# State-space scan: the end of a sequence is worked off in the step of the next sequence

### What is the reference?

```python
xz = hidden_states @ in_proj_w.T                    # hidden_states: the layernorm of the stream
x, z = jnp.split(xz, 2, axis=-1)                    # 512 features each
x = silu(causal_conv4(x) + conv_b)                  # "u" in the kernel
dt = softplus(x @ dt_w.T + dt_b)                    # 8 heads
Bm, Cm = x @ B_w.T, x @ C_w.T                       # 8 heads x 64 states
A = -jnp.exp(A_log)
def step(h, inp):                                   # over the tokens
    A_bar = jnp.exp(A * dt_t)
    h = A_bar * h + dt_t * B_t * x_t
    y_t = einsum('bhpn,bhn->bhp', h, C_t) + D * x_t
y = layernorm(y, ln_w, ln_b) * silu(z)
output = y @ out_proj_w.T                           # added to the stream
```

### Which lines change?

- The tail of sequence s (layernorm of y, turn, gate, output product, sum with the stream, store) moves into the step of sequence s+1: the turn of y behind the b products, the output product behind the c products. There are three buffers of x in place of two, and x is loaded two sequences ahead.
- B dot C: each head's product contracts its own 64 rows (cT is no longer kept twice with zeros), and the two heads of a pair write different PSUM banks. The product with the old state takes two heads in one matmul, with a state that has zeros in the other head's rows; it uses the ring of banks.
- The sums of log decays: two fp32r matmuls with a split `a` in place of one fp32 matmul. GpSimd makes two triangle tiles in place of one.
- The last b_tok transpose of each sequence is gone.
- Off VectorE: both layernorm applications, the first tap of the convolution, the copy of c and the high part of the gated y go to ScalarE; u times dt goes to GpSimd. Two of four convolutions come ahead of the scan.
- ScalarE copies all four z products out of the ring and applies Silu behind that.

```diff
-        x = sb("x", [P, 2, TT, D])
+        x = sb("x", [P, 3, TT, D])
-        ps_scores = psum("ps_scores", [P, HALF, P])
+        ps_scores = psum("ps_scores", [P, 2, 4, P])
-        ps_y_old = psum("ps_y_old", [P, DI])
...
 GpSimd, step:
                 for i in range(HALVES):
                     c, h = i // 2, i % 2 * HALF
                     wait(pool, log_decay_summed, s, i - 1)
-                    pool.tensor_tensor(a_tri[:, i % 2], triangles[:, 0, :].unsqueeze(1).broadcast_to([P, HALF, P]),
-                                       per_head(a[:, c, h:h + HALF], P), ALU.mult).then_inc(a_tri_done.sem, 1)
+                    for part, tri in ((a_hi, a_tri_hi), (a_lo, a_tri_lo)):
+                        pool.tensor_tensor(tri[:, i % 2], triangles[:, 0, :].unsqueeze(1).broadcast_to([P, HALF, P]),
+                                           per_head(part[:, c, h:h + HALF], P), ALU.mult).then_inc(a_tri_done.sem, 1)
+                    if i == 1:
+                        if not last:
+                            norm(s + 1)
+                        for k in range(TT):
+                            wait_read(pool, ring, *at(s, f"u_tok{k}"))
+                            pool.tensor_tensor(heads(u_dt[:, k, :]), heads(u_tok[:, k, :]), per_head(dt[:, k, :]),
+                                               ALU.mult).then_inc(u_dt_done.sem, 1)
...
 ScalarE, step:
-                for m in range(IB):
-                    take(f"b{m}", bT[:, m, :], ACT.Copy)
+                for m in range(2):
+                    take(at(s, f"b{m}"), bT[:, m, :], ACT.Copy)
+                if s:
+                    y_normalise(s - 1)
+                for m in range(2, IB):
+                    take(at(s, f"b{m}"), bT[:, m, :], ACT.Copy)
+                if s:
+                    y_turned(s - 1)
...
+                for m in range(IB):
+                    if s:
+                        gated_hi(s - 1, m)
+                    take(at(s, f"c{m}"), cT[:, m, :], ACT.Copy)
+                if not last:
+                    normalise(s + 1)
...
                 if not last:
-                    for m in range(IB - 1):
+                    for m in range(IB):
                         silu(s, m)
-                    gates(s, 1 - slot)
-                    silu(s, IB - 1)
-                for f in range(IB):
-                    take(f"y{f}", bT[:, f, :], ACT.Identity, bias=ln_w[:, 1, f:f + 1], scale=ln_w[:, 0, f:f + 1])
+                    for m in range(IB):
+                        take(at(s, f"z{m}"), z[:, 1 - slot, m, :], ACT.Copy)
+                    for m in range(IB):
+                        gate(s, m, 1 - slot)
...
 VectorE, scan:
-                    if i % 2 and not last:
-                        conv(s, i // 2)
+                    if i in (1, 3) and not last:
+                        conv(s, 2 + i // 2)
...
 TensorE, step:
+                from_u(s, "b", bw_hi, bw_lo)
...
+                if s:
+                    y_turn(s - 1)
+                from_u(s, "c", cw_hi, cw_lo)
+                if s:
+                    out_product(s - 1)
+
+                for name, source, chunks in (("u_tok", u, TT), ("b_tok", bT, TT - 1)):
...
 log_decays(i):
-                    pe.matmul(ps_decay[:, i % 2], triangles[:, 1, :], a_tri[:, i % 2], start=True, stop=False)
+                    pe.matmul(ps_decay[:, i % 2], behind[:, :], a_tri_hi[:, i % 2], start=True, stop=False)
+                    pe.matmul(ps_decay[:, i % 2], behind[:, :], a_tri_lo[:, i % 2], start=False, stop=False)
 b_dot_c(i):
                     for n in range(HALF):
-                        r, q, tok = (h + n) % 2, (h + n) // 2, slice(c * P, (c + 1) * P)
-                        mm = pe.matmul(ps_scores[:, n, :], bT[:, q, tok], cT[:, r, q, tok], start=True, stop=True)
+                        q, tok = (h + n) // 2, slice(c * P, (c + 1) * P)
+                        mm = pe.matmul(ps_scores[:, n % 2, n // 2, :], bT[rows(n), q, tok], cT[rows(n), q, tok],
+                                       start=True, stop=True)
 y_from_state(c):
-                    for head in range(H):
-                        mm = pe.matmul(ps_y_old[:, head * HD:(head + 1) * HD], cT[:, head % 2, head // 2, c * P:(c + 1) * P],
-                                       state[:, head // 2, :], start=True, stop=True)
+                    for q in range(H // 2):
+                        mm = pe.matmul(ps[:, ring.bank(*place), q * P:(q + 1) * P], cT[:, q, c * P:(c + 1) * P],
+                                       state[:, q, :, :].rearrange("p r d -> p (r d)"), start=True, stop=True)
```

More of the change, by code:

```diff
@@ L1732, in uses, with at, of_next, of_tail @@
             return [(f"{name}{i}", reader) for i in range(n)]
[L1734 to L1739, removed]
+        ahead = uses("turn", FB, "dve") + uses("u", IB, "act")
+        b_uses, c_uses = uses("b", IB, "act"), uses("c", IB, "act")
+        y_uses, out_uses = uses("y", IB, "act"), uses("out", TT // 2, "dve")
+        tok_uses = uses("u_tok", TT, "act") + uses("b_tok", TT - 1, "act")
+        z_uses, old_uses = uses("z", IB, "act"), uses("y_old", TT - 1, "dve")
+        scan_uses = old_uses + z_uses
+        first = [("first_" + use, reader) for use, reader in b_uses + c_uses + tok_uses + ahead + scan_uses]
+        each = b_uses + y_uses + c_uses + out_uses + tok_uses + ahead + scan_uses
+        closing = ([("last_" + use, reader) for use, reader in y_uses + out_uses])
+        end = b_uses + y_uses + c_uses + out_uses + tok_uses + old_uses + closing
+        ring = Ring(ctx, nc, "ssm_ps", 2, ahead + z_uses + first, each, end, skipped=each)
+        def at(s, use):
+            return (None, "first_" + use, False) if s == 0 else (s, use, s == SEQS - 1)
+        def of_next(s, use):
+            return (None, use, False) if s is None else at(s, use)
+        def of_tail(s, use):
+            return (s, "last_" + use, True) if s == SEQS - 1 else at(s + 1, use)
+        def after(s):
+            return 0 if s is None else s + 1
         consts_in, filled = sem("consts_in"), sem("filled")
@@ L1744, in mamba_phase @@
         a_exp_done, consts_made = sem("a_exp_done"), sem("consts_made")
-        x_in_sem = signal("x_in", 1, unit=16)
-        x_stored = signal("x_stored", 1, credit=2, unit=16)
+        x_in_sems = [signal(f"x_in{i}", 1, unit=16) for i in range(2)]
+        x_stored = signal("x_stored", 1, unit=16)
         alone, alone_pool = sem("waits_of_dve"), sem("waits_of_pool")
@@ L1899, in _, with take, normalise @@
             give_credits(act, [decay_done])
+            def take(place, out, func, **more):
+                wait_filled(act, ring, *place)
+                act.activation(out, ps[:, ring.bank(*place), :], func, **more).then_inc(ring.free["act"], 1)
+            def normalise(s):
+                wait(act, shift_done, s, 1)
+                if s > 1:
+                    wait(act, y_done, s - 2, TT - 1)
+                for t in range(TT):
+                    act.activation(xn[:, t, :], x[:, s % 3, t, :], ACT.Identity, bias=shift[:, t:t + 1],
+                                   scale=rstd[:, t:t + 1]).then_inc(xn_done.sem, 1)
@@ new lines, in y_normalise, with y_turned @@
+            def y_normalise(s):
+                wait(act, y_shift_done, s, 1)
+                for c in range(TT):
+                    act.activation(u_tok[:, c, :], u_tok[:, c, :], ACT.Identity, bias=y_shift[:, c:c + 1],
+                                   scale=y_rstd[:, c:c + 1]).then_inc(yn_done.sem, 1)
+            def y_turned(s):
+                for f in range(IB):
+                    take(of_tail(s, f"y{f}"), u_pad[:, f, PAD:], ACT.Identity, bias=ln_w[:, 1, f:f + 1],
+                         scale=ln_w[:, 0, f:f + 1])
@@ L1930, in _ @@
             pad_in(None)
-            gates(None, 0)
+            for m in range(IB):
+                take(of_next(None, f"z{m}"), z[:, 0, m, :], ACT.Copy)
             for m in range(IB):
                 silu(None, m)
+            for m in range(IB):
+                gate(None, m, 0)
             def step(s, slot, last):
-                def take(use, out, func, **more):
-                    wait_filled(act, ring, s, use, last)
-                    act.activation(out, ps[:, ring.bank(s, use, last), :], func, **more).then_inc(ring.free["act"], 1)
                 wait(act, dt_raw_done, s, 1)
@@ L2017, in u_low, with gated, gated_low, add_out @@
             def u_low(s, m):
-                wait(dve, u_done, 0 if s is None else s + 1, m + 1)
+                wait(dve, u_done, after(s), m + 1)
                 dve.tensor_tensor(u_lo[:, m, :], u[:, m, :], u_hi[:, m, :], ALU.subtract).then_inc(u_split.sem, 1)
-            norm_stats(0, 0)
-            norm_apply(0, 0)
+            def gated(s, f):
+                wait_read(dve, ring, *of_tail(s, f"y{f}"))
+                wait(dve, z_done, s, f + 1)
+                dve.tensor_tensor(u_pad[:, f, PAD:], u_pad[:, f, PAD:], z[:, s % 2, f, :], ALU.mult).then_inc(g_gated.sem, 1)
```

(89 more changed lines are left out.)

315 lines of the change are left out of this document (152 added, 163 removed).

### What does the profiler show before the change?

The page is one execution under the profiler, slowest core; times in us unless marked ns, Lnnn a source line. Parts: engine busy times, 40 slices in busy tenths (PEclk is TensorE's granted clock), DMA queues, the critical chain, the costliest instruction groups (busy, mean ns, idle before and its releaser), DMA issues. The chain is left out here.

```text
span 4356.4 us, 64250 instructions
## 1 busy us (share of the span) xinstructions
PE 3731.9 (86%) x23551; PEld 2939.9 (67%) x23615; DVE 2655.0 (61%) x6203; ACT 1950.6 (45%) x3382; POOL 1772.2 (41%) x1567
## 2 busy tenths in 40 slices
PE   5799999995776577769989889999999779999998
PEld 5355555554555466647777777777777668888887
DVE  2577777775675677745666655565666467445554
ACT  0355555564555566633232323333223234455654
POOL 4667777721222455511211111112211156526775
PEclk9799999997888799979998989999999889999999
DMA  4555555532212111110000000000000054334442
GB/s 77 101 120 119 122 120 118 118 78 62 73 63 77 41 39 39 35 52 11 10 10 11 11 10 20 11 10 11 10 11 11 6 190 134 63 85 158 142 158 84
DMA packets 191474, 285.29 MB, mean 65 GB/s; under 512 B 24930, under 2 KB 172457, under 8 KB 182457
## 3 DMA queue, kind: packets, MB, share of 16 engines
q1 hardware_dynamic: 173800, 211.84, 19.3%
q0 software_dynamic: 17360, 69.34, 5.0%
HBM read 189.32 MB, written 93.39 MB: 65 GB/s over the span
## 5 line engine op out<-in xcount | busy, mean ns | idle before, releaser
L717 DVE CUSTOM_DVE_ANT_0 att_masked<-att_ps_s,att_mask_wide 128x512 f32<-128x512 f32 (+3 forms) x1024 | 453.3, 484 | 137.0 <-PE att_ps_s L835 109.8
L595 ACT ACTIVATE att_weights<-att_ps_t 128x512 f32<-128x512 f32 x640 | 365.4, 598 | 202.4 <-PE att_ps_t L852 201.7
L83 PE MATMUL moe_ps_out<-moe_w_hi,moe_hid_hi 128*128 128x256 f32 x1056 | 302.9, 287 | 31.1 <-DVE moe_hid_lo L2756 31.1
L2641 ACT ACTIVATE moe_hid<-moe_ps_hid,moe_b_col 128x512 f32<-128x512 f32 x264 | 181.7, 688 | 306.1 <-PE moe_ps_hid L85 306.1
L2756 DVE TENSOR_TENSOR moe_hid_lo<-moe_hid,moe_hid_hi 128x512 fp32r<-128x512 f32 x264 | 202.7, 773 | 181.7 <-ACT moe_hid_hi L2644 178.2
L85 PE MATMUL moe_ps_out<-moe_w_hi,moe_hid_lo 128*128 128x256 f32 x1056 | 299.3, 283 | 0.0
L84 PE MATMUL moe_ps_out<-moe_w_lo,moe_hid_hi 128*128 128x256 f32 x1056 | 298.6, 283 | 0.0
L850 PE MATMUL att_ps_t<-att_q_rows,att_k_rows 98*128 98x512 bf16 (+3 forms) x1024 | 277.9, 311 | 1.2 <-ACT att_weights L595 1.2
L835 PE MATMUL att_ps_s<-att_k_rows,att_q_rows 96*128 96x512 bf16 (+3 forms) x1024 | 255.1, 311 | 18.8 <-DMA att_k_rows<-att_heads 15.4
L83 PEld LDWEIGHTS moe_ps_out<-moe_w_hi,moe_hid_hi 128*128 128x128 f32 x1056 | 199.8, 189 | 58.5 <-DVE moe_hid_lo L2756 48.8
L1407 POOL TENSOR_TENSOR ffn_sq_acc<-ffn_sq_acc,ffn_hid_sq 128x512 f32<-128x512 f32 x112 | 158.2, 1412 | 180.0 <-ACT ffn_hid_sq L1462 177.3
(11 more groups left out here) (385 smaller groups left out, 11536.4 us busy)
## 6 DMA issues: line engine op xcount, KB each, us to landing
att_heads<-att_head_split SPq DMA_DIRECT2D x64, 384.0 KB, 2.5
att_k_rows<-att_heads SPq DMA_DIRECT2D x192, 128.0 KB
att_q_rows<-att_heads SPq DMA_DIRECT2D x32, 384.0 KB, 4.5
h<-att_h SPq DMA_DIRECT2D x16, 512.0 KB, 5.6
att_q_rows<-att_heads SPq DMA_DIRECT2D x32, 256.0 KB, 5.3
attended<-att_xb SPq DMA_DIRECT2D x16, 512.0 KB, 2.9
mlp_x<-attended SPq DMA_DIRECT2D x16, 512.0 KB, 5.9
mlp_res<-h SPq DMA_DIRECT2D x16, 512.0 KB, 5.2
```

Source lines behind the costliest of these rows:

```text
L83: pe.matmul(out, w_hi, x_hi, start=first, stop=False, skip_group_check=shared_bank)
L595: act.activation(weights[:, n % PT_SLOTS, :], ps_t[:, n % BANKS_T, :], ACT.Exp).then_inc(exp_done, 1)
L717: done = dve.tensor_tensor_reduce(masked[:, n % 3, at:at + size], bank[:, at:at + size], mask_wide[:, SEQ - size:SEQ], 1.0, -3.0e38, ALU.a ...
L2641: act.activation(hid[:, h % RING, :], ps_hid[:, h % RING, :], ACT.Relu, bias=b1_col[:, n % 3, k:k + 1])
```

### How fast was the old version?

| | |
|---|---|
| Time, median of 3 runs | 4355.14 us (4354.97 to 4362.02) |
| Time of the profiled execution | 4358.27 us |
| Span in the profile | 4356.4 us |
| First and last start of the line that begins a sequence's step (L2042) | 1920.6 and 3401.5 us, 15 steps apart |
| TensorE busy in the whole span | 3731.9 us (86%) |
| VectorE busy in the whole span | 2655.0 us (61%) |
| ScalarE busy in the whole span | 1950.6 us (45%) |
| GpSimd busy in the whole span | 1772.2 us (41%) |

### Did it help?

Run time went down by 0.86%.

The changed kernel takes 4320.74 us (median of 4 runs, 4318.63 to 4320.95) against 4357.31 us before (4 runs, 4354.97 to 4362.02): ratio 0.9914, 95% interval 0.9896 to 0.9931. That is 36.6 us less; 217 us less was forecast. The way was right, the size was not.

A forecast was written before the change was run, and what follows sets the result against it. TensorE was taken to bound the steps, busy 90.2 of 99 us. 3.4 + 3.2 + 1.8 + 0.5 (transposes) + 4 + 3 - 2 = 14 us per step, 210 us over 15 steps, gave 4140 us, range 4070 to 4230.

The forecast's parts named there:

- what leaves TensorE in the scan: Per step in the scan: lighter decay sums 3.4 us, old-state products 3.2 us and B dot C products 1.8 us leave TensorE.
- scores: B dot C products in the scan: 64 records of 0.11 us per step; 1.8 us counted as saved.
- old state: Old-state products in the scan: 48 records of 0.13 us per step become half as many, saving 3.2 us.
- decay sums: Decay sums in the scan: 16 records of 0.44 us per step become 16 of about 0.23, saving 3.4 us.
- half of the half: B dot C pairs side by side would save 3.5 us per step; 1.8 counted, as no row shows such a pair.
- the tail behind the next sequence's products: Outside the scan: layernorm, gate and split of y get a block of products as cover; 7.5 us per step forecast there.
- the cover for the tail: Outside the scan: of 8.8 us per step without a TensorE record, about 4 go.
- against it stand new waits in the scan, 2 us: In the scan: GpSimd's added triangle tiles and u times dt products bring new waits, costing 2 us per step.
- it shouldn't bind: VectorE in the scan: loses some 5 us of convolution per step, so it was not expected to set the pace.
- GpSimd as the danger: Scan: VectorE's traffic stretches GpSimd's work to 1.6 us and more, TensorE starves to low clock; some 4400 us; slower 0.05.
- with fewer waits ahead of them I count 3 back: Behind the scan: 24 us at granted clock 0.79 lose 5 us per step, of which 3 us return.
- Prologue and last step about even: Outside the 15 counted steps: the prologue and the last step together were taken to change the time by about nothing.

### Why was the prediction right in its way and wrong in its size?

The forecast was 14 us per step, 210 us in all, and 4140 us for the kernel, 217 us less than before: 7.5 us per step outside the scan and 6.4 us in it. Measured were 36.6 us in all. A step went from 98.5 to 94.8 us in the mean of 13: outside the scan it got 5.6 us shorter, near the forecast, and in the scan 1.9 us longer, where the forecast failed.

**The main cause.** The change takes TensorE's work out of the scan, but there TensorE and VectorE wait for each other in turn, and where a convolution is still in between, VectorE's part got longer: 9.1 us up to its read of y, where it had been 8.1 us with 0.8 us of waiting in it. TensorE waits for it (3.36 us in one place where it had waited 0.92 us), its granted clock falls from 1.0 to 0.5, and groups after that take nearly twice as long (1.97 us against 1.10). In a scan of 34.6 us it has the low clock for 13.9 us, before the change 2.6 of 32.7. With nothing but 44 matmuls per step whose results nothing uses, put where TensorE waits, the changed kernel took 4212.8 us, 108 us less, and the low clock went from 21.0 to 5.5 us per step. The same matmuls in the kernel before cost 8.3 us. So 108 of the 181 us by which the forecast missed come back with the clock. In one scan after the change the clock fell, rose and fell again (0.84 over the scan), and with the filling matmuls the scan of the same sequence ran wholly at 1.00. Which gap makes it fall is open: with the odd heads' state left out, TensorE's longest wait for the read of y was 1.9 us, and the low clock still lasted 14.5 us of a scan.

**Right, a little too large: what leaves TensorE in the scan.** Forecast were 8.4 us per step for scores, old state and decay sums; 7.3 us are measured. By the distance from one group's start to the next at full clock, scores fell from 0.89 to 0.64 us for four heads (2.0 us per step of 8 groups, forecast 1.8), the old-state product from 1.83 to 0.99 us (2.5 us for 3, forecast 3.2) and the decay sums from 0.91 to 0.56 us (2.8 us for 8, forecast 3.4). Two heads side by side save a good quarter of their time, not half; the forecast had counted half of the half, and that came out.

**Right: the tail behind the next sequence's products.** The forecast was 7.5 us outside the scan, with the cover for the tail and the clock as its main terms. The two outer stretches lost 5.6 us per step; without the 1.5 us by which the scan begins later, 7.2 us. The scan begins later because VectorE is still at the convolutions that were put ahead of it. With the tail put back into its own step, the kernel took 4477.7 us, 157 us more than with the tail moved and 117 us more than the kernel before. The 157 us are more than the move won over the kernel before, since ScalarE's layernorm of y, new with this change, then keeps TensorE waiting 3.5 us per step.

**Wrong: "against it stand new waits in the scan, 2 us".** This is the step that failed. The scan was taken as bounded by TensorE, and a wait in it as a small price. TensorE's idle time in the scan, by its records, went from 3.1 to 8.3 us in the mean of 13 steps, 5.2 us more and not 2, and the low clock came on top. VectorE was as loaded as TensorE there (22.3 and 22.0 of 25 us), as the prediction itself read, so work taken off TensorE could become time saved only where VectorE's part shrank too. VectorE was said to lose 5 us of convolution in the scan, so that it shouldn't bind. Two of four convolutions did leave, and its busy time in the scan went from 27.2 to 23.5 us; but where the other two stayed it binds. The forecast left out that the state in two halves costs 3.0 us per step more, 2.1 us of it because 64 partitions take as long as 128 (423 and 425 ns) and 0.9 us because the decay of the state takes longer beside GpSimd (656 ns against 418), and that the taps go from 871 to 1040 ns. With the odd heads' state left out the kernel took 4269.2 us, 51 us less. In all, moving the first tap off VectorE bought next to nothing: 13.0 us of convolution per step before (12 taps of 871 ns, 4 first taps of 644 ns), 12.5 us after (12 of 1040 ns).

**Partly right: GpSimd as the danger.** The forecast of a slower end had GpSimd's triangles stretched to 1.6 us and more and TensorE starved to the low clock by them. They took 1.12 us (high part) and 1.20 us (low part) in the mean, and among TensorE's waits from 2024 to 3254 us there is none for GpSimd; GpSimd's operations stretched VectorE's. With the low triangle tiles made only once the taps took 887 ns, the decay of the state 415 ns and the kernel 4263.7 us, 57 us less. The trace of the changed kernel shows it operation by operation: the 61 taps that had none of GpSimd's operations of 0.9 us and more beside them took 748 ns in the mean (737 to 753), the 131 others 1147 ns (744 to 1562). The decay of the state took 417 ns without such a neighbour (35 times, 409 to 423) and 933 ns with one (29 times, 653 to 1712); with the low triangle tiles made once it never had one, and took 415 ns. The scores product, which reads one input from PSUM, took 676 ns without (48 times) and 678 ns with (80 times). The low part of the gated y runs while GpSimd is idle, and stayed at 692 ns. A second input in SBUF is not needed for it: before the change the first tap, which reads one 128x512 tile, took 538 ns in the mean alone (49 times) and 951 ns beside a triangle tile (15 times).

**Wrong: "with fewer waits ahead of them I count 3 back" for the clock.** Outside the scan the low clock went from 11.8 to 7.1 us per step: it shrank behind the scan from 11.8 to 3.5 us, and 3.6 us came anew under the b products. At half speed 4.7 us less are worth 2.4 us at most, by estimate, near the 3 that were counted. What the sum put at nothing is the clock in the scan: 11.3 us more at the low level, so that 14.4 us per step became 21.0.

**What the two terms add up to.** With filling matmuls and both omissions together (the odd heads' state never updated, the low triangle tiles made once) the kernel took 4166.6 us, 154 us below the changed kernel and 198 us below the kernel before. The omissions take back operations that the change had added on VectorE and GpSimd, but in a form that leaves out parts of what the model computes. With that reserve, most of the forecast gain is there once the clock and VectorE's part are out of the way. The share of each of the omissions at full clock was not separated; together they are 46 us there, where singly, at the falling clock, they were 51 and 57 us.

**"Prologue and last step about even" was wrong for the last step.** In the traces the 15 steps from the first sequence's first b product to the last sequence's got 61.6 us shorter (1481.3 to 1419.7 us), and 13.8 us of that were lost in the last step. From the first b product of the last sequence to the first product of the next phase it took 112.5 us before (3401.7 to 3514.2) and 126.3 us after (3348.8 to 3475.1): one tail more now stands in the last step and another behind it. And the first b product of all came 8.7 us later (1929.1 us against 1920.4). Of these, 7.0 us arise ahead of the state-space block, in phases that the change doesn't touch (its first load is issued at 1869.1 us against 1862.1). They are not a cost of the change: in the kernel before with the filling matmuls, which is the same up to there, the load is issued at 1867.7 us, and in all eight traces between 1862.1 and 1869.3 us. It is a difference between executions, and the trace of the kernel before is the earliest of them.

### What carries over to other kernels?

Before crediting work taken off the engine that seems to bound a loop, ask which chain closes the loop and whether the other engine on it gets shorter too. If it doesn't, the saved work becomes idle gaps, and on TensorE such gaps can cost more than they are long: here a wait of 3.4 us was followed by groups that took 1.97 us in place of 1.10. Look at the busy time between two hand-overs and not over the whole loop; here VectorE's fell by 3.7 us over the scan and still held TensorE up in one part of it. Look at the granted clock stretch by stretch, and try a few matmuls without a use in the gaps to see what the clock is worth. Work that is moved to GpSimd is to be charged also to VectorE's operations beside it (here the taps went from 871 to 1040 ns in the mean; the product with an input in PSUM stayed at 678 and 677), and an operation split over partitions is to be counted as two whole ones (here 423 ns each, where one took 425).

### What did the runs show of the hardware that wasn't expected?

- Added work made a kernel faster: 44 bf16 matmuls of 256 columns per step took 108 us off 4320.7 us. In that kernel, scans that never had the low clock took 29.4 us each, those with 10.2 us of it 32.5 or 32.6 us.
- The clock fell in scans in which TensorE's longest wait for the read of y was 1.9 us (the kernel without the odd heads' state), for 14.5 us of 32.5 in the mean.
- It fell in a scan whose longest wait was 3.4 us and in which TensorE was busy for 25.3 of 33.8 us; in the same kernel with the filling matmuls it was busy for 25.9 of 29.4 us and the clock stayed up.
- Two heads' products that contract 64 rows each and write to different banks: 0.64 us for four heads at full clock against 0.89 us with 128 rows, where half the rows were zeros: more than half the time.
- A VectorE operation on 64x256 takes 423 ns, on 128x256 425 ns.
